# A block of attention and routed experts: part of each tile's gate and up products made turned, and the first tiles in another order

## The edit

Each tile's gate is made in two parts: 448 columns as before (tokens on the partitions, weights moving), and 256 with the weights as the fixed operand and z moving, 128 columns at a time. Up is made in the same way. The turned 256 of the product need no turn, so four turns stand for six. Two more edits go with it: the order of the first tiles and of the routing is another (the norm product of the last experts goes behind the ranks, the map of weights ahead of the second tile's products, the first down weights' low part ahead of the first hidden products), and the Newton roots that VectorE makes have fewer, combined steps.

```diff
+TURNED = 2
+TW = TURNED * P
+RW = I - TW
+PARTS = [(0, RW), (RW, TW)]
...
+            for i in range(3):
+                step(dve.tensor_tensor(tmp, root, root, ALU.mult))
+                step(dve.scalar_tensor_tensor(tmp, tmp, -0.5, var, ALU.mult, ALU.mult))
+                step(dve.scalar_tensor_tensor(root, tmp, 1.5, root, ALU.add, ALU.mult))
...
-            for t in range(3):
-                gather(t)
+            gather(0)
             down_scales()
+            gather(1)
+            gather(2)
...
-                if t < E:
-                    down_high(t)
+                if t + 1 < E:
+                    down_high(t + 1)
                 act.wait_ge(th_prod, t + 1)
-                act.activation(ht_hi, ps_h[:, 0:IC * P].rearrange("p (c n) -> p c n", c=IC),
+                act.activation(ht_hi[:, TURNED:], ps_h[:, 0:4 * P].rearrange("p (c n) -> p c n", c=4), ACT.Copy)
+                act.wait_ge(hid_ready, 2 * t + 2 + FIRST)
+                act.activation(ht_hi[:, 0:TURNED], hid[:, 4 * P:].rearrange("p (c n) -> p c n", c=TURNED),
                                ACT.Copy).then_inc(hth_ready, 1)
...
+            down_low(0)
             hidden(0)
             z_low(1)
-            turned_low(0)
-            down_low(0)
-            hidden(1)
-            z_low(2)
-            down_low(1)
...
-            weigh(0)
-            turned_low(1)
-            for t in range(2, TILES):
+            turned_low(0)
+            for t in range(1, TILES):
                 hidden(t)
...
-            norms(G - 1)
-
             pe.wait_ge(const_done, CONST_B)
             pe.wait_ge(route, M_STEP)
...
             pe.matmul(ps_o[:, 0:E], ones16[:], n16[:], start=True, stop=True).then_inc(counts, 1)
+            norms(G - 1)
...
-                for c in range(IC):
+                for c in range(4):
                     last = pe.transpose(ps_h[:, c * P:(c + 1) * P], hid[:, c * P:(c + 1) * P], ident[:])
...
+                    in_rows = [(k, z, part) for k in range(KC) for z, part in ((zt_hi, 0), (zt_hi, 1), (zt_lo, 0))]
+                    in_turn = [(m, 3 * k + n, z[:, k], part, k) for m in range(TURNED) for k in range(KC)
+                               for n, (z, part) in enumerate(((zt_hi, 0), (zt_lo, 0), (zt_hi, 1)))]
+                    for i, (k, z, part) in enumerate(in_rows):
+                        of_rows = pe.matmul(pg[:, 2 * half, 0:RW], z[:, k], weights(part, k, TW, RW),
+                                            start=(i == 0), stop=(i == 5))
+                        if i == 5:
+                            of_rows.then_inc(gu_prod, 1)
+                        for m, n, z_k, of_part, of_k in in_turn[TURNED * i:TURNED * (i + 1)]:
+                            of_turn = pe.matmul(pg[:, 2 * half + 1, m * P:(m + 1) * P],
+                                                weights(of_part, of_k, m * P, P), z_k, start=(n == 0), stop=(n == 5))
+                    of_turn.then_inc(gu_prod, 1)
...
-            pe.wait_ge(dsum_moved, 1)
-            e_of.append(gate_up(1, e_of[1], turned=0))
-            turn_z(2)
-
             pe.wait_ge(parts, 6)
             for i in range(NI):
                 last = pe.matmul(ps_y[:, 0:2 * TC], b_hot[i // NT][:, i % NT],
                                  a_w[:, i].rearrange("p c n -> p (c n)"), start=(i == 0), stop=(i == NI - 1))
             last.then_inc(w_map_prod, 1)
+            pe.wait_ge(dsum_moved, 1)
+            e_of.append(gate_up(1, e_of[1], turned=0))
+            turn_z(2)
```

More of the change, by code:

```diff
@@ L51 @@
 IL = I - (IC - 1) * P
-CW = I // 2
+TURNED = 2
+TW = TURNED * P
+RW = I - TW
+PARTS = [(0, RW), (RW, TW)]
 EP = 32
@@ L55 @@
 NEWTON_STEPS = 3 + 3 * 4
+SHORT_STEPS = 2 + 3 * 3
 ZSCALE = 256.0
@@ L355, in of_group, with roots_on_vector, step @@
             return run
+        def roots_on_vector(dve, g, which):
+            link = nt_link[which]
+            base = g * NEWTON_STEPS if which else 0
+            mean, var, root, tmp, shift_by = (mv[:, which, :, 0], *(newton[:, which, i] for i in range(4)))
+            def step(ins):
+                nonlocal base
+                base += 1
+                ins.then_inc(link, 1)
+                dve.wait_ge(link, base)
+            dve.wait_ge(mv_ready[which], (g + 1) * GT)
+            if g:
+                dve.wait_ge(z_ready, g * GT)
+            step(dve.tensor_scalar(var, mv[:, which, :, 1], EPS, None, ALU.add))
+            step(dve.tensor_scalar(root.bitcast(I32), var.bitcast(I32), -0.5, float(0x5F3759DF),
+                                   ALU.mult, ALU.add))
+            for i in range(3):
+                step(dve.tensor_tensor(tmp, root, root, ALU.mult))
+                step(dve.scalar_tensor_tensor(tmp, tmp, -0.5, var, ALU.mult, ALU.mult))
+                step(dve.scalar_tensor_tensor(root, tmp, 1.5, root, ALU.add, ALU.mult))
+            dve.scalar_tensor_tensor(shift_by, mean, -1.0, root, ALU.mult, ALU.mult).then_inc(root_ready[which], 1)
         def roots(eng, g, which):
-            link, base = nt_link[which], g * NEWTON_STEPS
+            link = nt_link[which]
+            base = g * NEWTON_STEPS if which else (g - 1) * NEWTON_STEPS + SHORT_STEPS
             mean, var, root, tmp, shift_by = (mv[:, which, :, 0], *(newton[:, which, i] for i in range(4)))
@@ L409, in _ @@
                 sp.dma_start(dn_raw(e), w_dn[e]).then_inc(dn_loaded[e], 16)
+            for s in range(2):
+                sp.wait_ge(added[s], 16 * (TILES // 2 + 1 - s))
         @block.gpsimd
@@ L525, in _ @@
             pool.wait_ge(x1_stored, 16 * G)
+            for i in range(2):
+                pool.wait_ge(z_stored[i], 16 * (G // 2))
             def weights_in_tiles(c, w):
@@ L531, in _ @@
             pool.wait_ge(idx_ready, 1)
-            for i in range(2):
-                pool.wait_ge(z_stored[i], 16 * (G // 2))
             def gather(t):
@@ L581, in _ @@
                 add_rows(t)
-            for s in range(2):
-                pool.wait_ge(added[s], 16 * (TILES // 2 + 1 - s))
         @block.scalar
@@ L723, in _ @@
                 norm_z(g - 1)
[L724 to L727, removed]
+            squares(G - 1, 0, 0)
+            squares(G - 1, 0, 1)
+            squares(G - 1, 1, 0)
             act.wait_ge(route, 9)
             act.activation(rt("e", (NT,)), rt("d", (NT,)), ACT.Exp).then_inc(dexp, 1)
+            squares(G - 1, 1, 1)
+            shorten(G - 1)
             for e in range(E):
@@ L759, in act_tile @@
                     act.wait_ge(hid_ready, 2 * t + FIRST)
-                    act.activation(gate[:, c * CW:(c + 1) * CW], pg[:, c, 0:CW], ACT.Silu,
+                    at, width = PARTS[c]
+                    act.activation(gate[:, at:at + width], pg[:, c, 0:width], ACT.Silu,
                                    scale=inv_tile[:, t:t + 1]).then_inc(gate_ready, 1)
@@ L772, in _ @@
             z_high(0)
+            down_high(0)
             act.wait_ge(route, INV_STEP)
@@ L796, in _ @@
             stats(0, 0)
-            roots(dve, 0, 0)
+            roots_on_vector(dve, 0, 0)
             dve.wait_ge(root_ready[0], 1)
@@ L891, in last_norm @@
             def last_norm():
-                roots(dve, G - 1, 1)
+                roots_on_vector(dve, G - 1, 1)
                 dve.wait_ge(root_ready[1], G)
@@ L972, in _ @@
             assert (m_step, steps[0]) == (M_STEP, M_STEP + 1), steps
-            move_norms(G - 1)
             w = rt("w", (TOPK, NT))
@@ L1001, in _ @@
                  dve.tensor_scalar(r3_i32[:], r_i32[:], 7, None, ALU.arith_shift_right))
+            move_norms(G - 1)
             link(dve.tensor_copy(row[:], r2_i32[:]), dve.tensor_copy(col[:], r3_i32[:]))
@@ L1043, in hidden @@
             def hidden(t):
[L1044 to L1055, removed]
+                dve.wait_ge(gu_prod, 4 * t + 3)
+                dve.wait_ge(gate_ready, 2 * t + 1 + FIRST)
+                dve.wait_ge(th_prod, t)
+                dve.scalar_tensor_tensor(hid[:, 0:RW], pg[:, 2, 0:RW], uinv_tile[:, t:t + 1], gate[:, 0:RW],
+                                         ALU.mult, ALU.mult)
+                dve.scalar_tensor_tensor(hid[:, RW:RW + IL], pg[:, 2, RW - IL:RW], uinv_tile[:, t:t + 1],
+                                         gate[:, RW - IL:RW], ALU.mult, ALU.mult).then_inc(hid_ready, 1)
+                dve.wait_ge(gu_prod, 4 * t + 4)
+                dve.wait_ge(gate_ready, 2 * t + 2 + FIRST)
+                dve.wait_ge(htl_ready, t)
+                dve.scalar_tensor_tensor(hid[:, 4 * P:], pg[:, 3, 0:TW], uinv_tile[:, t:t + 1], gate[:, RW:],
+                                         ALU.mult, ALU.mult).then_inc(hid_ready, 1)
             def weigh(t):
@@ L1064, in turned_low @@
             def turned_low(t):
-                at_last = (IC - 1) * P
+                low_of_turn, at_last = ht_lo[:, TURNED:], 3 * P
                 dve.wait_ge(hth_ready, t + 1)
-                dve.tensor_tensor(ht_lo.rearrange("p c n -> p (c n)"), ps_h[:, 0:at_last],
```

(33 more changed lines are left out.)

## What the kernel has to compute

```python
# x: (2, 1024, 256); 16 heads over a context of 64 rows; 8 experts, I = 704, two per token
x = x + xattn(layernorm(x), ctx, ctx, wq, wk, wv, wo, mask)
xf = layernorm(x).reshape(-1, 256)
logits = xf @ w_router.T
topw, topi = top_k(softmax(logits), 2)             # then divided by their sum
gate = silu(einsum('th,eih->eti', xf, w_gate))     # 704 wide
up = einsum('th,eih->eti', xf, w_up)
down = einsum('eti,ehi->eth', gate * up, w_down)
x = x + sum over the token's two experts of weight * down
```

## Baseline

| | |
|---|---|
| median of three runs | 445.93 us (445.7 to 447.13) |
| the profiled execution | 445.52 us, span 443.8 us |
| TensorE busy | 376.3 us (85%), weight loads 267.1 us (60%) |
| VectorE, ScalarE, GpSimd busy | 276.5, 211.7, 151.4 us |
| TensorE busy, 145 to 173 us | 5.05 us of 28.0, granted clock 0.50 |
| TensorE busy, 173 to 194 us | 15.04 us of 21.0, granted clock 0.83 |
| TensorE busy, 210 to 430 us | 218.68 us of 220.0, granted clock 1.00 |
| share of the chain that ended last | TensorE 75%, VectorE 12% |

### Profiler output for the unedited kernel

How to read it: one execution, slowest core, us unless ns; L and a number is a source line. 1 busy time by engine, 2 the same in 40 slices (tenths; PEclk the granted TensorE clock), 3 DMA queues, 4 the chain that set the end, 5 groups by cost and what they waited for, 6 DMA issues and landing times.

```text
span 443.8 us, 8803 instructions
## 1 busy us (share of the span) xinstructions
PE 376.3 (85%) x2809; PEld 267.1 (60%) x2809; DVE 276.5 (62%) x561; ACT 211.7 (48%) x335; POOL 151.4 (34%) x249
## 2 busy tenths in 40 slices
PE   3879999999783214689999999999999999999980
PEld 2345556665442112467777777777777777777760
DVE  4676575987969597559876455545554555454540
ACT  1266476877653895436654332433243333333320
POOL 7332040130400147422444434443344334432221
PEclk9999999999997555989999999999999999999996
DMA  8995011110112941111222222221232223222200
GB/s 287 426 423 212 1 48 49 47 50 1 47 49 83 387 194 37 37 16 33 38 37 44 38 48 39 43 33 34 49 49 29 46 43 49 32 42 32 25 3 0
DMA packets 17176, 35.26 MB, mean 79 GB/s; under 512 B 2832, under 2 KB 13328, under 8 KB 16112
## 3 DMA queue, kind: packets, MB, share of 16 engines
q1 hardware_dynamic: 9216, 24.74, 14.4%
q0 software_dynamic: 7488, 9.32, 13.1%
q10 hardware_dynamic: 432, 0.66, 0.4%
HBM read 26.31 MB, written 9.31 MB: 80 GB/s over the span
## 4 chain that ended last, share of the span: by engine, by line
PE 75%; DVE 12%; issue 5%; ACT 3%; DMA 2%; POOL 1%; ACTq 0%; POOLq 0%; DVEq 0%
PE psum L1369 31%; PE psum L1349 6%; PE psum L1385 5%; PE psum L1168 5%; PE psum L1386 5%; PE psum L1387 5%; PE psum L1180 3%; DVE gu L877 2%; PE psum L1153 2%; PE psum L1338 2%; PE psum L1209 2%; PE psum L1222 2%; PE psum L1234 2%; DMA region_a<-in_wv 1%; PE psum L1170 1%
## 5 line engine op out<-in xcount | busy, mean ns | idle before, releaser
L1369 PE MATMUL psum<-gu,region_b 128*128 x936 | 148.0, 315 | 2.5 <-DVE region_b L926 2.5
L1369 PEld LDWEIGHTS psum<-gu,region_b 128*128 128x128 f16 x936 | 92.0, 98 | 48.7 <-issue 3.1
L547 POOL DMA_INDIRECT out<-xn,s_idx x39 | 61.8, 1585 | 145.4 <-DVE xn L1061 136.4
L768 ACT ACTIVATE region_b<-psum 128x768 f16<-128x768 f32 x39 | 31.6, 810 | 78.2 <-PE psum L1349 78.2
L1048 DVE SCALAR_TENSOR_TENSOR region_b<-psum,uinv_tile,region_b 128x352 f32<-128x352 f32 x78 | 45.2, 583 | 35.3 <-PE psum L1369 35.0
L1385 PE MATMUL psum<-region_a,region_b 128*128 x195 | 53.9, 276 | 6.7 <-DVE slot_map L1086 4.5
L1067 DVE TENSOR_TENSOR region_b<-psum,region_b 128x640 f16<-128x640 f32 x39 | 32.1, 823 | 36.2 <-ACT region_b L768 36.2
L1387 PE MATMUL psum<-region_a,region_b 128*128 x195 | 53.9, 276 | 0.0
L1386 PE MATMUL psum<-region_a,region_b 128*128 x195 | 53.9, 276 | 0.0
L760 ACT ACTIVATE region_b<-psum,inv_tile 128x352 f32<-128x352 f32 x78 | 42.8, 553 | 18.9 <-PE psum L1369 16.0
L538 POOL DMA_INDIRECT region_b<-z_rows,g_idx x39 | 42.7, 1094 | 15.7 <-issue 11.5
(11 more groups left out here) (205 smaller groups left out, 557.0 us busy)
## 6 DMA issues: line engine op xcount, KB each, us to landing
gu<-in_w_gu SPq DMA_DIRECT2D x8, 1408.0 KB, 20.2
region_a<-in_w_dn SPq DMA_DIRECT2D x8, 768.0 KB, 9.5
region_b<-in_x SPq DMA_DIRECT2D x4, 512.0 KB, 6.6
out<-region_b SPq DMA_DIRECT2D x4, 512.0 KB, 3.2
z_rows<-z_s SPq DMA_DIRECT2D x4, 512.0 KB, 3.0
region_b<-z_rows,g_idx POOLq DMA_INDIRECT x39, 2.9
out<-xn,s_idx POOLq DMA_INDIRECT x39, 3.8
region_a<-in_wk ACTq DMA_DIRECT2D x1, 256.0 KB, 2.7
```

The source lines that it names most:

```text
L547: pool.indirect_dma_start(out=out, out_offset=bass.IndirectOffsetOnAxis(ap=s_idx[:, t:t + 1], axis=0), in_=y_out[:, t % 2], in_offset=None ...
L1369: last = pe.matmul(pg[:, c, 0:CW], z[:, k], gu[:, bass.ds(e, 1), part, k, c * CW:(c + 1) * CW] .rearrange("p o n -> p (o n)"), start=(k == ...
```

## Timing with the edit

Slower: a run takes 0.54% more time than it did.

The changed kernel took 449.65 us (median of eight runs, 447.76 to 450.78) against 446.58 us (444.79 to 448.07): a ratio of 1.0054, 95% interval 1.0029 to 1.008. It is 0.5% slower, where 431 us were forecast. The profiled execution took 450.01 us, with a span of 448.3 us.

A forecast was written before the change was run, and what follows sets the result against it. From the third tile on TensorE alone was taken to set the pace. 445.9 - 7.5 (tiles) - 7.5 (ahead of them) = 431 us, range 426 to 439.

The forecast's parts named there:

- 7.5 us less in the tiles: Tiles from the third on, where TensorE sets the pace: about 0.2 us saved per tile, 37 tiles, 7.5 us.
- 7.5 us less ahead of them: Front: 7.5 us saved through ranks freed from the weight norms, fewer Newton steps and an earlier first down product.
- VectorE and ScalarE keep over a microsecond of slack: Tiles: with TensorE alone setting the pace, both other engines were to keep over a microsecond of slack.
- TensorE's part: Gate and up products: 12 wide at 190 ns and 24 narrow at 54 ns, 3.6 us against 3.58.
- the way to slower that the forecast named: Tiles: 24 narrow products each show their weight load, 98 ns for 54; 31 us lost, about 469 us; slower 0.05.
- 0.2 forecast: One tile: two fewer turns save about 0.22 us while the products keep their columns; about 0.2 us in all.
- near 187 us: Front: turns after the first down products expected near 187 instead of 194.08, 6 to 7 us sooner, earlier gains partly included.
- Four Newton steps fewer: Last norm: steps some 0.2 us apart, 0.8 us saved, and perhaps some at the start.
- The norm product behind the ranks: Routing: ranks no longer stand behind the weight norms; about 1 us of that reaches the first tile.

## Review

### Why the prediction was wrong

**Where the time went.** The forecast was 7.5 us less in the tiles and 7.5 us less ahead of them. The profiled execution of the changed kernel is 4.5 us longer than that of the kernel before: 2.1 us up to the turns of the last group's z (attention), 0.7 us less from there to the turns after the first down products, 8.6 us more in the next six tiles, 5.7 us less in the 31 tiles after these, and 0.2 us more at the end. So the two terms that failed are the early tiles and the front.

**The main cause.** The change made the high part of the next expert's down weights on ScalarE ahead of the copies that the down products need. That high part waits for VectorE's low part of the same tile: six waits of 22.8 us in sum, none of which the kernel before had. It stretched six tiles from 38.4 to 47.0 us. With this one operation behind the copies the changed kernel took 440.68 us (0.9874 of the kernel before, where the change was 1.0054); with the order of the down weights' splits alone, put into the kernel before, it took 452.74 us (1.0173). Both directions give 1.7 to 1.8%, some 8 us.

**The step that failed** in the tiles is that VectorE and ScalarE keep over a microsecond of slack, for all 37 tiles. The full tiles read for it lie near 301 to 308 us, where it holds. It does not hold in the tiles up to 242 us, where 1.6 us of ScalarE and 1.8 us of VectorE go to the splits of the down weights. The kernel before shows that already: VectorE was busy for 6.43 of the 6.51 us of an early tile, and for 3.30 of the 6.31 us of a late one. Each row has a stretch, its length, the busy time of TensorE, its weight loads, VectorE, ScalarE and GpSimd (instructions in brackets), and the granted clock:

```profile
207.00:213.51 6.51, 6.51 (x49) 4.86 (x49) 6.43 (x10) 3.65 (x5) 2.64 (x2) 1.00 0.13 23
...
301.90:308.21 6.31, 6.31 (x52) 4.91 (x51) 3.30 (x7) 2.30 (x4) 2.64 (x2) 1.00 0.10 23
```

What cost most was not the amount of work but its order. The same work with the copies first took 38.7 us in the six tiles, 8.3 less than the 47.0; the 2 us that are left over six free tiles (36.8) lie mainly in tiles where VectorE has little room or none (busy for 6.96 of 7.02 us in the longest). The forecast did not name the diff's `down_high(t + 1)` for `down_high(t)`. It is earlier in the program and later in what it has to wait for. An engine that works in order holds what stands behind the waiting operation: in such a tile the copies started 3.32 us after the turns began (205.96 - 202.64), in a late tile 0.64 us after (304.38 - 303.74). The Trainium skill states the same, in "TensorE: Matmul & The Clock Gate", section "Architectural detail: the array is 16× 32×32, not 1× 128×128": the queues of ScalarE and VectorE are strictly first in, first out. The trace agrees: the copies start at 205.96 us, when the high part that began at 204.47 makes way.

**TensorE's part was right.** 12 wide and 24 narrow products took 304.18 to 307.79 us, 3.61 us, against 3.6 forecast; one wide and two narrow ones begin 0.30 us after the ones before, which is about what 704 columns take at 2.4 GHz (0.293 us). The weight loads, 99 ns each, stayed hidden, so the way to slower that the forecast named (31 us for loads that show) did not come. A tile that runs free gained 0.18 us for 0.2 forecast. With the products in turn alone the stretch of the tiles shrank by 4.7 us of the 37 x 0.18 = 6.7 possible, and some 2 us went in the first tiles: 1.0 us where the granted clock was 0.85, and about 1 us where VectorE was full.

**The front's 7.5 us did not come.** The forecast saw the turns after the first down products near 187 us; they came at 195.48. Measured from the turns of the last group's z, so that the attention does not count, it is 51.14 us against 51.88: 0.7 us gained. Four Newton steps fewer did save their 0.8 us (VectorE's roots 2.3 in place of 3.2 us from first to last), but they lie ahead of that point. What was gained ahead of the first down products was lost ahead of the second tile's products. The kernel before had the turns of the last group's z and the first turns of the products at 142.20 and 182.06 us, and the turns after the first down products at 194.08:

```profile
142.20 1.97 PE L1257 MATMUL psum<-ident,z_s 128*128 128x128 f32 x8 [7.09 <-ACT z_s L598]
...
182.06 0.82 PE L1349 MATMUL psum<-ident,region_b 128*128 128x128 f32 x6
```

The changed kernel had them at 144.34, 190.31 and 195.48 us. The second stretch fell from 12.02 to 5.17 us, which is the 6 to 7 us of the forecast; the first rose from 39.86 to 45.97 us, a cost that the forecast did not name. With the order of the down weights' splits alone, put into the kernel before, both together were 50.26 us. So by this comparison the first down weights' parts made earlier gave some 1.6 us, and the other edits to the front gave nothing on top of it. Two things stand against their gain:

1. The norm product behind the ranks freed the ranks (their first product came 4.89 us after the turn of the last logits in place of 6.37), but moved GpSimd's seven small scale operations into the time when VectorE writes the one-hot tiles. The timeline of both engines in the changed kernel:

```profile
158.26 1.43 POOL L526 TENSOR_SCALAR wsq_all<-wsq_all 128x6 f32<-128x6 f32 x1
159.63 2.29 DVE L1043 TENSOR_TENSOR xn<-iota,row 128x2048 f16<-128x2048 f16 x1
159.77 2.22 POOL L528 TENSOR_SCALAR wsq_all<-wsq_all 128x6 int32<-128x6 int32 x1
...
161.95 2.29 DVE L1043 TENSOR_TENSOR o_raw<-iota,row 128x2048 f16<-128x2048 f16 x1
162.07 2.29 POOL L529 TENSOR_SCALAR wexp<-wsq_all 128x6 int32<-128x6 int32 x1
...
166.43 2.33 POOL L553 TENSOR_TENSOR head_work<-zt,tok 128x1280 f16<-128x1280 f16 x1
```

   Operations of 0.2 us last as long as VectorE's operation beside them, and GpSimd's token product, which the list of the tiles' tokens waits for, starts at 166.43. With the norm product put back (on top of the copies put first), the list of tokens that this product gives came 3.2 us sooner after the logits, and the turns after the first down products 0.25 us sooner. So this loss is real and worth little by then.

2. The product for the map of the routing weights, now ahead of the second tile's products, waits for GpSimd until 185.81 us (2.42 us). GpSimd now has the down scales, two gathers and two products of 3.13 and 2.33 us before it. The second tile's products start 13.2 us after the first turn of z (187.92 - 174.72), where it was 9.0 (180.26 - 171.24). That the first down products then ran 0.11 us apart and not 0.21, and no longer wait 4.5 us, wins somewhat more back. No run undid this alone, so its price by itself stays open.

### What to carry to other kernels

Before an operation is moved ahead on an in-order engine, ask what it waits for at its new place and which ready work stands behind it; "earlier" in the program can be later in time. Read slack in the stage where the edit acts: a steady tile says nothing of the tiles that share their engines with a preparation. A part of a product made with its operands exchanged cost TensorE next to nothing at 128 columns (3.61 us for the 36 products against 3.58 for the 24 before) and saved two turns of six, but it pays only where the engines that copy and split its results have room.

### What the runs showed of the hardware

- Weight loads of 128 x 128 float16 hid behind a stream of one product of 448 columns and two of 128, each with a new load: 0.30 us for the three, with loads of 99 ns.
- GpSimd and VectorE took turns where VectorE wrote its float16 one-hot tiles, and did not share. Together, GpSimd's token product took 4.36 us from 159.05 and VectorE's second one-hot tile 4.30 us from 161.25 in the kernel before; undelayed they took 2.33 and 2.29. The ends fit one after the other: 161.22, 163.41 and 165.55 us. The Trainium skill says so in "SBUF — State Buffer", section "SBUF: two separate sides", for some kinds of VectorE operation, those with two inputs in SBUF among them: the port pair of the two engines is an exclusive lock, held for the whole instruction. The rows above, with small operations stretched from 0.2 to 2.29 us, agree. Beside VectorE's small operations of the ranks the same GpSimd operations took 0.20 to 0.25 us (153.62 to 155.66 us in the kernel before).
- The clock after a short pause can go either way. In the changed kernel the last tile's 17 down products came after 2.48 us of idle time at a granted clock of 0.50 (1.2 GHz), and the first 14 began 0.21 us apart; in the kernel before, after 2.21 us, at 1.00 (2.4 GHz) and 0.11.
- The attention, the same in all six profiled kernels but for the Newton steps, brought the turns of the last group's z at 141.97 to 145.42 us. In four of the six the granted clock between 25 and 40 us was 0.89 to 0.92, in two 1.00. Spans of single executions differ by up to 3.5 us there, and the comparisons above go stage by stage. The medians hold some of it too: the mean granted clock was 0.941 to 0.946 in the eight runs of the kernel before beside the experiments, and 0.932 to 0.943 in the eight of the changed kernel. What lowers it is not shown.
